# Transformer block with routed experts: routing and experts in one program, with their constants loaded earlier

### What is the reference?

```python
q = ln(latents); x = latents + mha(q, q, ...)            # self-attention, 16 heads
x = x + mha(ln(x), ln(tokens), ...)                      # cross-attention
h = ln(x); logits = h @ rw.T + rb
vals, idx = top_k(logits, 2); gates = softmax(vals)
h1 = gelu(einsum('nd,efd->enf', h, fc1_w) + fc1_b)
eo = einsum('enf,edf->end', h1, fc2_w) + fc2_b
out = x + sum over the token's two experts of gate * eo[expert, token]
```

### What was edited?

- Ten constants of the routing and the experts' `g` and `b` (with one `ident` for both) get buffers of their own that live through the whole kernel. SyncE loads these twelve in self-attention, at U == 9; `EARLY` grows by twelve.
- Routing and experts become one block: no meeting of all engines and no clearing of semaphores between them. Their buffers still share memory, so each engine waits for what it needs at the seam: all for `listed`, which VectorE raises with its last instruction; SyncE and GpSimd also for the store of the gates; TensorE also for `gates_kept` and for the weights.
- The gates are stored by ScalarE's queue, right behind the copy.
- The waits of VectorE and TensorE for constants go.

In the diff the `@block` parts up to `listed` are those of the routing, and from the second `@block.sync` on those of the experts.

```diff
+def fixed_buffers(nc, ctx):
+    shapes = {
+        "rev": [P, E], "tri": [P, P], "ones": [P, P], "tile_no": [1, SLOT_TILES], "token_p": [P, 1],
+        "token_t": [P, TOP, NT], "spare": [P, ROWS], "row_no": [P, ROWS], "place_no": [P, P], "ident": [P, P],
+        "moe_ln_g": [P, DC], "moe_ln_b": [P, DC]}
+    return {n: ctx.enter_context(nc.sbuf_tensor(f"fixed_{n}", shape, F32)) for n, shape in shapes.items()}
...
-    EARLY = 16 * (13 + 2 * len(K_STACK) + 2)
+    EARLY = 16 * (13 + 2 * len(K_STACK) + 2 + len(fixed))
...
+        def load_fixed():
+            for n, tile in fixed.items():
+                sp.dma_start(tile[:], a[n]).then_inc(early_consts, 16)
...
+            if U == 9:
+                load_fixed()
...
         @block.sync
-                for dst, key in ((rev, "rev"), (tri, "tri"), (ones, "ones"), (tile_no, "tile_no"),
-                                 (token_p, "token_p"), (token_t, "token_t"), (row_no, "row_no"),
-                                 (place_no, "place_no"), (spare, "spare"), (ident, "ident")):
-                    sp.dma_start(dst[:], c_dram[key]).then_inc(consts, 16)
                 for e in range(E):
...
-                sp.wait_ge(gates_kept, 1)
-                sp.dma_start(gate_rows.rearrange("(t p) a -> t (p a)", p=P), gates_turned[:]).then_inc(gates_stored, 16)
-                sp.wait_ge(w_loaded, 16 * 4 * E)
+            sp.wait_ge(listed, 1)
                 sp.wait_ge(gates_stored, 16)
...
         @block.scalar
                 act.activation(gates_turned[:], ps_gates[:], ACT.Copy).then_inc(gates_kept, 1)
+            act.wait_ge(gates_kept, 1)
+            act.dma_start(gate_rows.rearrange("(t p) a -> t (p a)", p=P), gates_turned[:]).then_inc(gates_stored, 16)
+            act.wait_ge(listed, 1)
+        @block.gpsimd
+            pool.wait_ge(listed, 1)
+            pool.wait_ge(gates_stored, 16)
...
         @block.tensor
                     mm.then_inc(gathered, 1)
+            pe.wait_ge(listed, 1)
+            pe.wait_ge(gates_kept, 1)
+            pe.wait_ge(w_loaded, 16 * 4 * E)
         @block.vector
-                dv.wait_ge(consts, 16 * 10)
...
-                step(dv.tensor_tensor(targets[:], tokens[:], spare_i[:], ALU.bitwise_or))
-                own()
+            dv.tensor_tensor(targets[:], tokens[:], spare_i[:], ALU.bitwise_or).then_inc(listed, 1)
+            dv.wait_ge(listed, 1)
...
         @block.sync
-                sp.dma_start(ident[:], ident_dram).then_inc(consts, 16)
-                sp.dma_start(g_col[:], ln_g).then_inc(consts, 16)
-                sp.dma_start(b_col[:], ln_b).then_inc(consts, 16)
         @block.tensor
-                pe.wait_ge(consts, 48)
         @block.vector
-                dv.wait_ge(consts, 48)
...
+def moe_phase(nc, fixed, logits, gate_rows, rows, tokens, targets, tile_expert, w_cut, w_parts, x_dram, out_dram,
+              b1_dram, b2_dram):
+    with ExitStack() as ctx:
+        sem = ctx.enter_context(semaphores(nc, "moe"))
+        shared = {n: sem(n) for n in ("w_loaded", "gates_kept", "gates_stored", "listed")}
+        block = ctx.enter_context(nc.Block())
+        route_program(nc, block, sem, shared, fixed, logits, gate_rows, rows, tokens, targets, tile_expert, w_cut,
+                      w_parts)
+        expert_program(nc, block, sem, fixed, x_dram, rows, tokens, targets, gate_rows, out_dram, tile_expert,
+                       w_parts, b1_dram, b2_dram)
```

More of the change, by code:

```diff
@@ L697, in front_phase @@
             attention_program(nc, actx, sem, block, "sa", heads, load, loaded, v_loaded, half_maxs, maxs, max_row,
-                              over, len(programs), early=early, **attention)
+                              over, len(programs), early=early, fixed=fixed, **attention)
 def early_buffers(nc, ctx):
@@ L1805, in _, with route_program @@
                     route(t - 4)
-def route_phase(nc, logits, gate_rows, rows, tokens, targets, tile_expert, c_dram, w_cut, w_parts):
+def route_program(nc, block, sem, shared, fixed, logits, gate_rows, rows, tokens, targets, tile_expert, w_cut, w_parts):
     with ExitStack() as ctx:
@@ new lines, in _ @@
+        @block.gpsimd
+        def _(pool):
+            pool.wait_ge(listed, 1)
+            pool.wait_ge(gates_stored, 16)
+        @block.tensor
+        def _(pe):
+            pe.wait_ge(chosen_ready, 1)
+            pe.matmul(ps_rank[:, 0:NT * E], tri[:], chosen[:], start=True, stop=True)
+            pe.matmul(ps_total[:, 0:NT * E], ones[:], chosen[:], start=True, stop=True
+                      ).then_inc(counted, 1)
+            pe.wait_ge(gates_ready, 1)
+            pe.transpose(ps_gates[:], gates[:].rearrange("p k t -> p (k t)"), ident[:]).then_inc(gates_ready, 1)
+            for n in range(len(chunks)):
+                pe.wait_ge(marked, n + 1)
+                for t in range(CHUNK):
+                    mm = pe.matmul(ps_ids[:, 0:2 * ROWS], at_place[n % 2][:, t, :],
+                                   ids[n % 2][:, t].rearrange("p k r -> p (k r)"),
+                                   start=(n == 0 and t == 0),
+                                   stop=(n == len(chunks) - 1 and t == CHUNK - 1))
+                mm.then_inc(gathered, 1)
+            pe.wait_ge(listed, 1)
+            pe.wait_ge(gates_kept, 1)
+            pe.wait_ge(w_loaded, 16 * 4 * E)
@@ L2012, in _ @@
-                own()
-                step(dv.tensor_scalar(slot_start[:], tile_start[:], float(ST), None, ALU.mult))
-                own()
-                step(dv.tensor_tensor(place[:], ps_rank[:, 0:NT * E].rearrange("p (t e) -> p t e", e=E),
-                                      before[:], ALU.add))
-                own()
-                step(dv.tensor_tensor(place2[:], place[:], wide_t(slot_start), ALU.add))
-                own()
-                for c in range(TOP):
-                    step(dv.tensor_tensor(picked[c][:], sel[c][:], place2[:], ALU.mult))
@@ L2081, in expert_phase, with expert_program @@
+            step(dv.tensor_copy(spare_i[:], spare_to[:]))
+            own()
+            step(dv.tensor_scalar(tokens[:], rows[:], N - 1, None, ALU.bitwise_and))
+            own()
+            dv.tensor_tensor(targets[:], tokens[:], spare_i[:], ALU.bitwise_or).then_inc(listed, 1)
+            dv.wait_ge(listed, 1)
+def expert_program(nc, block, sem, fixed, x_dram, rows, tokens, targets, gate_rows, out_dram, tile_expert, w_parts,
+                   b1_dram, b2_dram):
     (w1h, w1l), (w2h, w2l) = w_parts
@@ new lines, in _, with body @@
+        @block.scalar
+        def _(act):
+            act.preload_act_table(ACT.Gelu)
+            def body(i, u, more2, more1):
+                act.wait_ge(h1_ready[u], i)
+                act.wait_ge(b1_loaded[u], i * 16 + 16)
+                for fc in range(FC):
+                    if fc % HC == 0:
+                        act.wait_ge(up[u], i * 2 + fc // HC + 1)
+                    act.activation(h1[u][:, fc, :], ps_h[fc // HC][:, fc % HC, :], ACT.Gelu,
+                                   bias=b1[u][:, fc:fc + 1], scale=1.0 / W_SCALE).then_inc(gelus[u], 1)
+            pairs(act, body)
```

649 lines of the change are left out of this document (306 added, 343 removed).

### What did one profiled run look like?

The page is one execution under the profiler, slowest core; times in us unless marked ns, Lnnn a source line. Parts: engine busy times, 40 slices in busy tenths (PEclk is TensorE's granted clock), DMA queues, the critical chain, the costliest instruction groups (busy, mean ns, idle before and its releaser), DMA issues. The chain is left out here.

```text
span 1680.4 us, 29040 instructions
## 1 busy us (share of the span) xinstructions
PE 1451.7 (86%) x9973; PEld 750.6 (45%) x9974; DVE 1189.7 (71%) x1725; ACT 843.4 (50%) x1709; POOL 741.6 (44%) x465
## 2 busy tenths in 40 slices
PE   5996999999999999999548889863499999999996
PEld 3551222222222222222323445432388887888885
DVE  4758999999999999994366776425666565655653
ACT  2332888888888888888214445430032222222221
POOL 1005999999910000000131321110258876888784
PEclk8996999999999999999767878665599999999998
DMA  3577455564513112000455656445623322233231
GB/s 120 189 219 214 144 152 139 162 196 144 160 49 95 32 32 84 2 1 1 143 103 121 152 122 124 96 104 203 261 41 54 61 53 46 53 57 54 54 57 17
DMA packets 134790, 172.68 MB, mean 103 GB/s; under 512 B 30008, under 2 KB 100089, under 8 KB 134187
## 3 DMA queue, kind: packets, MB, share of 16 engines
q1 hardware_dynamic: 107499, 119.26, 26.6%
q0 software_dynamic: 27200, 52.24, 12.8%
HBM read 102.09 MB, written 66.25 MB: 100 GB/s over the span
## 5 line engine op out<-in xcount | busy, mean ns | idle before, releaser
L1118 DVE TENSOR_REDUCE sa_half_maxs<-sa_psm 128x2 f32<-128x1024 f32 x512 | 604.4, 1221 | 32.1 <-PE sa_psm L983 23.5
L1102 ACT ACTIVATE sa_p<-sa_pss 128x512 f32<-128x512 f32 x1024 | 532.9, 604 | 90.5 <-PE sa_pss L1026 90.3
L1026 PE MATMUL sa_pss<-sa_q,sa_k 49*128 49x512 f16 x1024 | 312.2, 385 | 7.7
L1041 PE MATMUL sa_pso<-sa_p,sa_v 128*32 128x512 f32 x2048 | 274.4, 608 | 18.8 <-ACT sa_o L1079 9.4
L2320 ACT ACTIVATE moe_h<-moe_psh,moe_b 128x256 f32<-128x256 f32 x312 | 122.2, 474 | 332.4 <-PE moe_psh L2257 332.4
L983 PE MATMUL sa_psm<-sa_k,sa_q 48*128 48x512 f16 x1024 | 259.7, 393 | 13.1 <-DVE sa_half_maxs L1118 12.8
L1026 PEld LDWEIGHTS sa_pss<-sa_q,sa_k 49*128 49x128 f16 x1024 | 77.7, 94 | 320.5 <-ACT sa_p L1102 265.2
L2255 PE MATMUL moe_psh<-moe_hh,w_high 128*128 128x256 f16 x624 | 172.8, 277 | 0.0
L1391 POOL TENSOR_TENSOR x_xb<-x_xb,early_bo 128x1024 f32<-128x1024 f32 x4 | 9.5, 2378 | 370.0 <-DMA x_xb<-in_x 370.0
L2256 PE MATMUL moe_psh<-moe_hl,w_high 128*128 128x256 f16 x624 | 172.8, 277 | 0.0
L2257 PE MATMUL moe_psh<-moe_hh,w_low 128*128 128x256 f16 x624 | 172.6, 277 | 0.0
(11 more groups left out here) (205 smaller groups left out, 2047.8 us busy)
## 6 DMA issues: line engine op xcount, KB each, us to landing
sa_w_stage<-in_w POOLq DMA_DIRECT2D x32, 512.0 KB, 5.4
dram_sa_v<-qkv_v_sb SPq DMA_DIRECT2D x8, 1024.0 KB, 5.3
dram_sa_qk_parts<-qkv_part SPq DMA_DIRECT2D x16, 512.0 KB, 6.7
sa_v<-dram_sa_v SPq DMA_DIRECT2D x16, 512.0 KB, 5.8
dram_w_high<-sa_w_high POOLq DMA_DIRECT2D x32, 256.0 KB, 2.7
dram_w_low<-sa_w_low POOLq DMA_DIRECT2D x32, 256.0 KB, 3.1
dram_sa_raw<-sa_o SPq DMA_DIRECT2D x4, 2048.0 KB, 8.8
w_high<-dram_w_high SPq DMA_DIRECT2D x16, 512.0 KB, 15.2
```

The source lines that it names most:

```text
L1026: pe.matmul(ps_s[place % SBANKS][:], k_st[u][rows, j0 + j, kt * kp:(kt + 1) * kp], q_st[u][rows, j0 + j, half * HALF:(half + 1) * HALF], s ...
L1041: mm = pe.matmul(ps_o[h * VW:(h + 1) * VW, :], v_st[u][:, kt, v_at:v_at + VW], probs[n % PSLOTS][h][:], start=(kt == 0), stop=(kt == key_t ...
L1102: act.activation(probs[n % PSLOTS][h][:], ps_s[place % SBANKS][:], ACT.Exp, scale=float(DH) ** -0.5).then_inc(read, 1)
L1118: dv.tensor_reduce(half_maxs[U % 2][:, at % 2, :, c], ps_m[z][:], AX_X, ALU.max).then_inc(taken, 1)
```

### What were the times without the change?

| | us |
|---|---|
| median of 3 runs | 1674.48 (1670.7 to 1675.24) |
| profiled execution | 1682.22 |
| its span, first to last instruction | 1680.4 |
| granted TensorE clock, mean over the span | 0.905 |
| PE busy | 1451.7 (86%) |
| DVE busy | 1189.7 (71%) |
| ACT busy | 843.4 (50%) |
| POOL busy | 741.6 (44%) |

### What did the forecast say?

The prediction took the expert loop as the bound, GpSimd holding the largest share, and VectorE's chain as setting the routing's end. Savings of 5.81 + 2.80 = 8.6 us from the median 1674.48 gave 1665.9 us, range 1659 to 1674.

### Faster or slower?

Change in run time: -0.78%.

| | kernel before | kernel after |
|---|---|---|
| median of the timed runs, same chip (20 each) | 1677.62 us (1670.59 to 1687.94) | 1663.35 us (1657.91 to 1674.42) |
| ratio after / before, 95% interval | | 0.9922 [0.9902, 0.9942] |
| profiled execution: time, span | 1682.22, 1680.4 us | 1671.7, 1669.8 us |
| routing's start to the first gather | 50.84 us | 42.32 us |
| first gather to the first matmul of layer 1 | 8.38 us | 7.94 us |

Against 1674.48, the median that the prediction started from, the ratio gives 13.1 us (0.0078 × 1674.48), with an interval of 9.7 to 16.4; forecast were 8.6.

A forecast was written before the change was run, and what follows sets the result against it.

The forecast's parts named there:

- Constants: At the routing's start, VectorE's first reduction no longer waits for constants: 5.81 us off the path.
- Hand-over: Between routing and experts, GpSimd waits only for VectorE's last instruction: 0.83 us instead of 3.63, so 2.80 us off.
- The three loads of the expert block: Identity, g and b are no longer loaded in the expert block, which did not wait for them: zero.
- Sum: Constants at the routing's start and hand-over to the experts together: 5.81 + 2.80 = 8.6 us saved.
- The signs: Profile marks that would refute it: gather over 2 us after VectorE's end, routing not near 1152.8, experts over 6 us off.
- Weights: In the routing, loads issue 4.45 us earlier and land by 1197.6, before the first tile's turn at 1199.3: cover 1.7 us.
- Rival A: At the seam, the gates' store lands only after the weights drain; saving shrinks by 3.4, to 1669.3 us; chance 0.10.
- The rule on rings: For the gates' store: SyncE and ScalarE have own rings, served in turns packet by packet; landing far sooner than 1175.
- Rival B: GpSimd's slips before scatters move with code position: one fewer gives 1659.6 us, one more 1672.2; chance 0.10 each.
- Rival C: In self-attention, SyncE's twelve issues overrun their gap by up to 6.9 us: 1672.8 us; chance 0.05.
- Rivals D and E: D: loop code refetched each pass, 1688.6 us, chance 0.04; E: VectorE's start waits for something else, about 1671.7, chance 0.03.
- What bounds the kernel: In the expert loop, GpSimd holds the largest share of the last-ending chain, then "issue" and TensorE.

The follow-up runs named there:

- e3: The changed kernel with all twelve constants loaded at the routing's start again and VectorE waiting for them; 1676.4 us, ratio 0.9994 to the kernel before.
- e6: The changed kernel with 96 more, already fulfilled waits in GpSimd's program ahead of the experts; 1666.79 us, ratio 0.9927 to the kernel before.
- e1: The changed kernel run again without any edit; 1667.46 us, ratio 0.9942 to the kernel before.
- e2: The kernel before with only the twelve constants loaded early and their waits removed, still two phases; 1667.85 us, ratio 0.9944 to the kernel before.
- e4: The changed kernel with the gates stored from SyncE's queue behind the weights again; 1671.19 us, ratio 0.9961 to the kernel before.
- e9: The changed kernel run once more without any edit; 1668.35 us, ratio 0.9928 to the kernel before.
- e8: The changed kernel with the cast of the hidden values to fp16 moved from VectorE to ScalarE; 1661.73 us, ratio 0.9911 to the kernel before.
- e5: The kernel before run again without any edit, timed once; 1673.66 us.
- e7: The changed kernel with 36 more small loads in self-attention, 48 in all; 1674.93 us, ratio 0.9977 to the kernel before.
- e10: e8 run once more, on the chip and beside the runs of e9; 1663.42 us, ratio 0.9888 to the kernel before.
- e11: e8 with TensorE's expert loop running 6 passes of six tiles instead of 18 of two; 1663.03 us, ratio 0.9903 to the kernel before.

### Why was the prediction right?

The direction, the size within its range, and the mechanism held. By its steps:

- **Constants, 5.81 us.** Measured 5.83, and e3 brings the wait back.
- **Hand-over, 2.80 us.** Measured 2.66: the price is 0.97 us, not the 0.83 of the earlier trace rows, though the pair of engines and the kind of instruction are the same (1.15 in e6, which has 96 waits ahead of it).
- **The three loads of the expert block, costed at zero.** This is the term that was missed. From the first gather to layer 1 it takes 7.8 to 7.9 us in e1, e2, e3, e4 and e9 (8.06 in e8, the most of any version with the early constants), and 8.38 and 8.42 in the two profiles of the kernel before. What e2 and e3 have in common with the changed kernel, and not with the kernel before, is that the expert block loads no constants of its own. It is worth 0.5 us. The gathers are issued at the same distances in both kernels, and the first tile is turned 4.29 and 4.33 us after the first gather; the second is turned 7.39 us after it before and 6.90 after the change (1211.00 less 1203.61, 1205.34 less 1198.44). So the half microsecond is in the landing of the second tile's tokens. SyncE issues the loads of the biases beside them 1.3 to 1.4 us later in the kernel before, where the constants go first. Which of those loads is in the way was not separated.
- **Sum.** 8.5 + 0.5 = 9.0 us, a ratio of 0.9946. The intervals of e1 and e9 hold it; the first comparison's, up to 0.9942, ends just short of it. The other 4 us of that comparison's 13.1 have no place in the stages which the change touches, and the stages beside them scatter by up to 9.3 us from one execution to the next with the same code, mostly with the granted clock. The twenty runs of the changed kernel in that comparison have a mean granted clock of 0.9122, the sixteen of e1 and e9, with the same code, 0.9105; at 1.4 us for each 0.001 that is 2.4 us (an estimate from the runs). So part of the surplus over the forecast looks like luck with the clock, and the rest I take for scatter too; the clocks of the twenty runs of the kernel before beside them are not known, so this is argued and not shown. Whether the earlier start shifts how often the clock falls in the expert stage, single profiles can't say.
- **The signs.** One of them was badly chosen: "if the start of the routing is not near 1152.8". It came at 1156.1 in the first profile, and between 1146.0 and 1156.3 in the twelve profiles of the experiments (1150.0 in e5, the kernel before), since the cross-attention ahead of it scatters. For the same reason the absolute times forecast (first gather near 1195, layer 1 near 1203.4) were off by 3 us, while the distances from the start of the routing were right.
- **Weights.** The cover held: the last transfers end near 1199.2, 43 us after the first issue, and the first tile is turned at 1202.77.
- **Rival A, late gates.** Its price was right, 3.4 us, in e4; its condition did not come: the store landed in 5.5 us from ScalarE's queue beside the same traffic. The rule on rings that the prediction cited from the Trainium skill, page "DMA: Bandwidth & Descriptors", section "Queues, rings and completion order", agrees with 5.5 against 14.2 us.
- **Rival B, moving slips.** What failed is "I suppose that these positions hang on where the code lies": e6 moved the code and the stops stayed. What does vary is what they set off, and it varies in both kernels. Its prices, 6.3 and 3.3 us a slip, took two things for one: in e2 the same four tiles lose 3.5 and 1.7 us to the late tokens alone, and the other 2.9 and 1.6 were the clock at 0.50.
- **Rival C.** No lateness at twelve loads (372.33); e7 shows that the fear was sound in kind, since lateness is given back in full.
- **Rivals D and E.** No stop of a loop's pass was new. "Today's loops show no such stop" holds for stops of 1.26 us; a smaller one, 0.46 to 0.56 us at the end of each pass of TensorE's loop, is in both kernels (0.46 before 1266.38 before the change). VectorE waits for nothing at its start.
- **What bounds the kernel.** "GpSimd, which issues the indirect transfers, holds the largest share": this led to no wrong number here, but in e8's expectation I took that share of the chain for the bound. e8 gave GpSimd slack at every tile without changing the pitch. For the next change that would have mattered.

The fastest of the study are the versions with the cast on ScalarE, at 0.9911 (e8), 0.9888 (e10) and 0.9903 (e11) of the kernel before, against 0.9922, 0.9942 and 0.9928 for the changed kernel. On the chip where both ran side by side the ratio of the medians of e10 and e9 is 1663.42 / 1668.35 = 0.997; six runs each, whose ranges overlap (1658.23 to 1667.42 and 1665.06 to 1673.56).

### What carries over to other kernels?

When two programs are joined, list every event that the old barrier waited for, and ask of each when it would come if the barrier were gone: here the barrier hid a store that sat behind the weights, and e2 and e4 show that either part of the saving shrinks until the store has a queue of its own. Cover for moved issues is counted in the free time of the issuing queue, not in bytes. And before a gain of half a per cent is read off two profiles, profile each kernel twice: the stages that repeat to 0.1 us carry the argument. Where a stage doesn't repeat, put the granted clock of each stretch beside it before looking for another cause.

### What did the runs show of the hardware that was not expected?

- The stops of 1.26 and 1.24 us before the 13th and the 26th scatter are untouched by 96 more instructions and by 12 more transfers on GpSimd. Their cause is open.
- Executions of the same expert code differ by 5 us, mostly because TensorE's granted clock falls to 0.50 for 6.8 and 3.4 us in some and not in others, though TensorE stood still for 3.6 us at that place in both kinds.
- A gather that meets VectorE's subtraction (two inputs, 2.29 us long) took 2.76 us, where one that meets nothing took 1.02.
- The same kind of hand-over, VectorE to GpSimd's indirect transfer, cost 0.83 us at the loop's scatter and 0.97 to 1.15 at the first gather.
- A store from ScalarE's queue landed in 5.5 us while the DMA engines were full, and in 14.2 us from the queue that the weights filled.
- TensorE stands still about 0.5 us (0.46 to 0.56) at the end of each pass of its loop; with passes three times as long, two tiles took 22.24 us in place of 22.56.
